# Layout of x, first products on two row halves, and the early blocks of a four-layer graph kernel

**Profile.** One profiled execution on the slowest core, in us unless ns is written; L12 is line 12 of the kernel. 1 busy time (PEld: TensorE's weight loads), 2 busy tenths in 40 slices (PEclk: granted clock), 3 DMA queues, 4 the chain that ended last, 5 costly groups with the idle time before them and its releaser, 6 DMA issues.

```text
span 1393.9 us, 13732 instructions
## 1 busy us (share of the span) xinstructions
PE 1356.5 (97%) x5728; PEld 539.6 (39%) x5728; DVE 499.9 (36%) x736; ACT 440.5 (32%) x341; POOL 50.7 (4%) x55
## 2 busy tenths in 40 slices
PE   7999999999999989999999999999999999999997
PEld 5333444332333324444344443333333344434443
DVE  4999877742332221100120100321212532233244
ACT  1110211113335565555466555255562000000000
POOL 0000000010000000000000000000000100000000
PEclk8999999999999999999999999999999999999999
DMA  9999999999999746787478785677859578869990
GB/s 381 421 420 422 422 420 422 421 421 421 422 421 354 262 181 249 259 277 278 168 271 294 256 275 205 220 263 274 296 191 355 185 267 279 289 227 416 421 411 16
DMA packets 65405, 433.92 MB, mean 311 GB/s; under 512 B 12224, under 2 KB 12608, under 8 KB 12736
## 3 DMA queue, kind: packets, MB, share of 16 engines
q1 hardware_dynamic: 60064, 431.73, 80.4%
q10 hardware_dynamic: 5280, 1.31, 0.4%
HBM read 431.71 MB, written 1.31 MB: 311 GB/s over the span
## 4 chain that ended last, share of the span: by engine, by line
PE 87%; DMA 8%; DVE 3%; issue 1%; POOL 1%; SPq 0%; POOLq 0%; DVEq 0%
PE acc L489 38%; PE acc_next L478 25%; PE acc_next L489 16%; DMA slot<-in_A_natural 4%; DMA slot<-in_A_transposed 4%; PE nat L512 3%; PE transposed L463 1%; PE nat L514 1%; PE nat L520 1%; POOL row_rstd L412 1%; PE nat L432 0%; PE transposed L499 0%; PE acc_next L424 0%; DMA par_sb<-in_par 0%; DVE work L540 0%
## 5 line engine op out<-in xcount | busy, mean ns | idle before, releaser
L489 PE MATMUL acc<-slot,features 128*64 128x512 f32 x2784 | 645.6, 603 | 11.9 <-DVE features L549 6.8
L396 ACT ACTIVATE slot<-slot 128x2048 f32<-128x2048 f32 x210 | 395.8, 1906 | 405.6 <-DMA slot<-in_A_transposed 182.4
L478 PE MATMUL acc_next<-slot,features 128*128 128x512 f32 x792 | 344.7, 594 | 0.0
L489 PEld LDWEIGHTS acc<-slot,features 128*64 128x64 f32 x2784 | 193.3, 138 | 390.9 <-issue 363.6
L489 PE MATMUL acc_next<-slot,features 128*64 128x512 f32 x1112 | 261.2, 594 | 0.0
L478 PEld LDWEIGHTS acc_next<-slot,features 128*128 128x128 f32 x792 | 148.8, 190 | 186.7 <-issue 185.1
L622 DVE TENSOR_REDUCE rowsums_then_x3T<-slot 128x4 f32<-128x2048 f32 x85 | 190.0, 2281 | 15.4 <-DMA slot<-in_A_natural 14.6
L633 DVE TENSOR_TENSOR acc_sb<-acc,partial 128x512 f32<-128x512 f32 x47 | 32.5, 691 | 449.6 <-PE acc_next L478 280.8
L489 PEld LDWEIGHTS acc_next<-slot,features 128*64 128x64 f32 x1112 | 78.5, 137 | 155.9 <-issue 152.4
L384 ACT ACTIVATE partial<-transposed 128x512 f32<-128x512 f32 x60 | 35.3, 593 | 204.2 <-PE transposed L463 204.2
L412 POOL TENSOR_TENSOR row_rstd<-row_square_sum,minus_half 128x4 f32<-128x4 f32 x50 | 50.4, 1008 | 1339.8 <-DVE row_square_sum L544 1339.8
(11 more groups left out here) (62 smaller groups left out, 305.2 us busy)
## 6 DMA issues: line engine op xcount, KB each, us to landing
slot<-in_A_transposed SPq DMA_DIRECT2D x325, 1024.0 KB, 6.0
slot<-in_A_natural SPq DMA_DIRECT2D x85, 1024.0 KB, 26.3
out<-features ACTq DMA_DIRECT2D x10, 128.0 KB, 13.5
slot<-in_x SPq DMA_DIRECT2D x1, 1024.0 KB, 5.0
slot<-in_x SPq DMA_DIRECT2D x1, 256.0 KB, 5.6
weights_sb<-in_weights SPq DMA_DIRECT2D x2, 112.0 KB, 5.0
vectors_sb<-in_vecs SPq DMA_DIRECT2D x1, 160.0 KB, 4.6
eye_sb<-in_eye SPq DMA_DIRECT2D x1, 64.0 KB, 5.0
```

Of the source, the lines that this page charges most:

```text
L396: nc.scalar.activation(slot_sb[bufs[dst]["slot"]][:], source[:], ACT.Square).then_inc(squares_done, 1)
L478: last = nc.tensor.matmul(bank[:], feats[:, st["J"] * TC + q, low:low + 2, :].rearrange("p b d -> p (b d)"), a[:, q, :], start=NEXT in fir ...
L489: last = nc.tensor.matmul(bank[half, :], x_op[:, st["J"] * TC + q, :], a[:, q, :], start=part in first and q < 2, stop=ends_here and q >= 2)
```

**Timings so far.**

| what | before |
|---|---|
| time, median of 3 runs (lowest to highest) | 1393.82 us (1391.25 to 1394.16) |
| the profiled execution's own time | 1395.95 us |
| its span | 1393.9 us |
| TensorE matmul (PE) busy | 1356.5 us, 97% |
| DVE, ACT, POOL busy | 499.9, 440.5, 50.7 us |
| loaded by the DMA engines | 433.92 MB, mean 311 GB/s |
| chain that ended last, by engine | PE 87%, DMA 8%, DVE 3%, issue 1%, POOL 1% |

**Computes.**

```python
# layer 0: u for rows 0..2047 (users), i for the other 3072 (items)
u = par_u[0] * par_u[1] * (diag_u[:, None] * x_u @ W_u) + x_u
i = par_i[0] * par_i[1] * (diag_i[:, None] * x_i @ W_i) + x_i
e = concatenate([u, i])
h = adj @ (adj.T @ e)
x = _layernorm(x + layernorm(h) * gamma + beta + x)
# layer 1
y = x
for W, b in ((W0, b0), (W1, b1), (W2, b2)):
    y = (adj * adj) @ y @ W.T + b
x = _layernorm(x + y)
# layer 2
x = _layernorm(x + 1.0 - 0.1 * x - 0.01 * sum(x * (adj @ x), axis=1))
# layer 3
neigh = (adj @ x) / (sum(adj, axis=1) + 1.0)
x = _layernorm(x + concatenate([x, neigh]) @ W.T)
```

**Patch.** x is loaded a second time, laid out transposed by the host: the columns of the lower 2560 rows on partitions 0 to 63, those of the upper 2560 rows on partitions 64 to 127 (1.31 MB). The 40 transposes and ten ACT copies are gone, and the 40 products alternate between the two halves of the partitions, in six groups of tiles. Block steps of sweep 0 wait for the groups of e that they read, and row 0 takes its blocks in another order. The small inputs move to ACT's queue, the copy of x into the features comes after e, and the loads into slots 16 and 17 wait for that copy. Row 1 has the early blocks 3 and 4 too: their second loads fall away, 32 transposes come in, and their step for sweep 1 is done in sweep 0.

```diff
--- before.py
+++ after.py
@@ -36,7 +36,7 @@
 
 
 
-EARLY = {0: range(0, NC), 1: range(5, NC)}
+EARLY = {0: range(0, NC), 1: range(3, NC)}
 
 
 W_USER, W_ITEM, W_L1_0, W_L1_1, W_L1_2, W_SELF, W_NEIGH = range(7)
@@ -49,6 +49,17 @@
 OPERAND = {0: 0, 1: 2, 2: 0, 3: 1, 4: 2, 5: 1, 6: 0, 7: 2}
 RESIDUAL = {1: 1, 4: 0, 5: 1, 6: 0}
 X_BUF = 1
+
+
+
+HALF = NT // 2
+E_GROUPS = [range(0, 8), range(HALF, HALF + 8), range(8, 16), range(HALF + 8, HALF + 16), range(16, HALF), range(HALF + 16, NT)]
+E_ORDER = [1, 5, 6, 2, 3, 7, 8, 4, 9]
+
+
+def e_groups_of(j):
+
+    return max(g for g, tiles in enumerate(E_GROUPS) for t in range(j * TC, (j + 1) * TC) if t in tiles) + 1
 
 
 def done_early(i, j):
@@ -93,7 +104,7 @@
     early, waiting = {}, []
     for i in range(NC):
         rows = [r for r in EARLY if i in EARLY[r]]
-        natural = [j for j in range(NC) if j not in rows]
+        natural = [j for j in (E_ORDER if i == 0 else range(NC)) if j not in rows]
         starts = {1 + 4 * q: r for q, r in enumerate(rows)}
         turning = []
         for at, j in enumerate(natural):
@@ -179,7 +190,7 @@
     return steps, bufs, turns, ends
 
 
-def layers_kernel(nc, out, Anat, At, x, weights, vecs, diag, par, eye):
+def layers_kernel(nc, out, Anat, At, x, xT, weights, vecs, diag, par, eye):
     f32 = mybir.dt.float32
     ALU = mybir.AluOpType
     ACT = mybir.ActivationFunctionType
@@ -278,7 +289,7 @@
         minus_half = sb("minus_half", [P, TC])
 
 
-        xT_sb = partial[0:D, :, :].rearrange("p c n -> p (c n)")
+        xT_sb = partial[:, 0:HALF * P // C, :].rearrange("p c n -> p (c n)")
         turned_sb = [partial[:, q * TC:(q + 1) * TC, :] for q in range(2)]
         x3T = spare[0:D, :]
 
@@ -288,18 +299,18 @@
 
         nat_halves = [b[:].rearrange("p a t d -> p (a t d)").rearrange("p (t e) -> p t e", t=TC) for b in nat]
         tr = [ps(f"transposed{q}", [P, C]) for q in range(2)]
-        xT_banks = [acc_next[0], acc_next[1], tr[0], tr[1]]
 
         slot_loaded = [sem(f"slot{q}_loaded") for q in range(SLOTS)]
         inputs_loaded = sem("inputs_loaded")
         x_loaded = sem("x_loaded")
-        x_transposed = sem("x_transposed")
-        xT_copied = sem("xT_copied")
+        xT_loaded = [sem(f"xT_loaded{h}") for h in range(2)]
+        weights_loaded = sem("weights_loaded")
         steps_done = sem("steps_done")
         squares_done = sem("squares_done")
         rowsums_done = sem("rowsums_done")
         dense_done = sem("dense_done")
         e_ready = sem("e_ready")
+        x_copied = sem("x_copied")
         acc_copied = sem("acc_copied")
         partial_saved = sem("partial_saved")
         projected = sem("projected")
@@ -313,7 +324,7 @@
         x3T_copied = sem("x3T_copied")
         dve_step = sem("dve_step")
         out_stored = sem("out_stored")
-        N_INPUTS = 6
+        N_INPUTS = 4
 
         def bcast4(ap):
 
@@ -332,22 +343,21 @@
             part, rows = x_parts[first >= BLOCK // D]
             return part[:, first - rows.start:end - rows.start, :]
 
-        dense_banks = [acc[0][:], acc[1][:], nat[0][:].rearrange("p a t d -> p (a t d)"),
-                       nat[1][:].rearrange("p a t d -> p (a t d)"), acc_next[0][:]]
+        nat_banks = [b[:].rearrange("p a t d -> p (a t d)") for b in nat]
+
+        dense_banks = [acc[0][:], acc[1][:], nat_banks[0], nat_banks[1], acc_next[0][:], acc_next[1][:]]
 
         block = ctx.enter_context(nc.Block())
 
         @block.sync
         def _(sp):
 
+            sp.dma_start(w_sb[0:D], weights).then_inc(weights_loaded, 16)
+            sp.dma_start(w_sb[D:P], weights).then_inc(weights_loaded, 16)
+            for h in range(2):
+                sp.dma_start(xT_sb[:, h * HALF * D:(h + 1) * HALF * D], xT[:, h * HALF * D:(h + 1) * HALF * D]).then_inc(xT_loaded[h], 16)
             for part, rows in x_parts:
                 sp.dma_start(part, x[:, rows, :]).then_inc(x_loaded, 16)
-            sp.dma_start(eye_sb[:], eye).then_inc(inputs_loaded, 16)
-            sp.dma_start(w_sb[0:D], weights).then_inc(inputs_loaded, 16)
-            sp.dma_start(w_sb[D:P], weights).then_inc(inputs_loaded, 16)
-            sp.dma_start(v_sb[:], vecs).then_inc(inputs_loaded, 16)
-            sp.dma_start(dg_sb[:], diag).then_inc(inputs_loaded, 16)
-            sp.dma_start(par_sb[:], par).then_inc(inputs_loaded, 16)
             for k, b in enumerate(bufs):
                 if b["kind"] != "load":
                     continue
@@ -358,17 +368,17 @@
                         sp.wait_ge(rowsums_done, rowsum_of_buf[b["before"]] + 1)
                 elif b["slot"] in X_SLOTS:
 
-                    sp.wait_ge(e_ready, NT // 8)
+                    sp.wait_ge(x_copied, 2)
                 source = Anat if b["s"] == 0 else At
                 sp.dma_start(slot_sb[b["slot"]][:], source[b["I"], b["J"]]).then_inc(slot_loaded[b["slot"]], 16)
 
         @block.scalar
         def _(act):
 
-            for g in range(NT // 8):
-                for h in range(2):
-                    act.wait_ge(x_transposed, 2 * g + h + 1)
-                    nc.scalar.copy(xT_sb[:, (2 * g + h) * C:(2 * g + h + 1) * C], xT_banks[(2 * g + h) % 4][0:D, :]).then_inc(xT_copied, 1)
+            act.dma_start(dg_sb[:], diag).then_inc(inputs_loaded, 16)
+            act.dma_start(par_sb[:], par).then_inc(inputs_loaded, 16)
+            act.dma_start(eye_sb[:], eye).then_inc(inputs_loaded, 16)
+            act.dma_start(v_sb[:], vecs).then_inc(inputs_loaded, 16)
 
             for t in range(len(turns)):
                 if t >= 2:
@@ -414,27 +424,24 @@
         @block.tensor
         def _(pe):
 
+            pe.wait_ge(weights_loaded, 32)
+            for q in range(HALF):
+
+                if q in (0, HALF // 2):
+                    pe.wait_ge(xT_loaded[0 if q == 0 else 1], 16)
+                for h in range(2):
+                    t = h * HALF + q
+                    g = 2 * (q // 8) + h
+                    w = W_USER if t < USERS // P else W_ITEM
+                    part = slice(h * D, h * D + D)
+                    last = nc.tensor.matmul(dense_banks[g][:, q % 8 * D:q % 8 * D + D], xT_sb[part, q * P:(q + 1) * P],
+                                            w_sb[part, w, :], start=True, stop=True)
+                    if t == E_GROUPS[g][-1]:
+                        last.then_inc(dense_done, 1)
+
+
             pe.wait_ge(inputs_loaded, 16 * N_INPUTS)
-            pe.wait_ge(x_loaded, 32)
-            for c in range(NC):
-                if c >= 4:
-
-                    pe.wait_ge(xT_copied, c - 3)
-                for q in range(TC):
-                    last = nc.tensor.transpose(xT_banks[c % 4][0:D, q * P:(q + 1) * P], x_tiles(c * TC + q, c * TC + q + 1)[:, 0, :], eye_sb[:])
-                last.then_inc(x_transposed, 1)
-            for g in range(NT // 8):
-
-                pe.wait_ge(xT_copied, 2 * g + 2)
-                for q in range(8):
-                    t = 8 * g + q
-                    w = W_USER if t < USERS // P else W_ITEM
-                    last = nc.tensor.matmul(dense_banks[g][:, q * D:(q + 1) * D], xT_sb[:, t * P:(t + 1) * P],
-                                            w_sb[0:D, w, :], start=True, stop=True)
-                last.then_inc(dense_done, 1)
-
-
-            pe.wait_ge(e_ready, NT // 8)
+            e_known = 0
             known = 0
             for k, st in enumerate(steps):
                 s, n, part = st["sweep"], st["n"], st["part"]
@@ -443,6 +450,9 @@
                 if needs(st) + 1 > known:
                     known = needs(st) + 1
                     pe.wait_ge(x_ready, known)
+                if s == 0 and part == THIS and e_groups_of(st["J"]) > e_known:
+                    e_known = e_groups_of(st["J"])
+                    pe.wait_ge(e_ready, e_known)
                 if st["source"] == "turned":
                     pe.wait_ge(turn_row_copied, (st["turn"] + 1) * TC)
                     a = turned_sb[st["turn"] % 2]
@@ -597,21 +607,28 @@
                 dve.wait_ge(x_ready, n + 1)
 
 
-            dve.wait_ge(x_loaded, 32)
-            for part, rows in x_parts:
-                link(V.tensor_copy(feat[X_BUF][:, rows, :], part))
             dve.wait_ge(inputs_loaded, 16 * N_INPUTS)
             link(V.tensor_tensor(pp_sb[:], par_sb[:, 0:4:2], par_sb[:, 1:4:2], ALU.mult))
             UT = USERS // P
             link(V.tensor_scalar(dg_sb[:, 0:UT], dg_sb[:, 0:UT], pp_sb[:, 0:1], None, ALU.mult))
             link(V.tensor_scalar(dg_sb[:, UT:NT], dg_sb[:, UT:NT], pp_sb[:, 1:2], None, ALU.mult))
-            for g in range(NT // 8):
-                rows = slice(8 * g, 8 * g + 8)
-                bank = dense_banks[g].rearrange("p (t d) -> p t d", d=D)
+            dve.wait_ge(x_loaded, 32)
+            for g, tiles in enumerate(E_GROUPS):
+
+                rows = slice(tiles[0], tiles[-1] + 1)
+                bank = dense_banks[g].rearrange("p (t d) -> p t d", d=D)[:, 0:len(tiles), :]
```

(19 more changed lines are left out.)

**Effect.** The edit hardly moved the run time (+0.18%).

The changed kernel took 1396.8 us (median of 20 runs, 1391.9 to 1400.05), the kernel before 1394.43 us in the same runs (1391.21 to 1396.45). The ratio is 1.0018, with a 95% interval of 1.0009 to 1.0026: 2.5 us slower. The forecast was 1.2 us faster. A ratio here is taken over all runs and can differ a little from the quotient of the two medians.

The account below looks back on a forecast made before the run. The prediction took transfers to bound the kernel up to 344.5 us, with TensorE close behind. It summed 1393.8 - 1.9 (0.79 MB fewer queued bytes) + 0.7 (slower queue start) = 1392.6 us, range 1389.6 to 1395.8.

Parts of the forecast that it names:

- a slower first window: First 5 us, 218 GB/s before: small weights lead the queue, so the engines fill later; estimated 0.7 us slower.
- the load at 344.5 us: Last load in the chain: bytes queued ahead of it set the time; 0.79 MB less gives 1.9 us less.
- the path: Up to 344.5 us: runs through loads; TensorE, about 8 us ahead, can't overtake its blocks and waits at the full queue.
- the time behind 344.5 us: Rest of the kernel after that load: nothing changes, and TensorE hardly waits for a transfer.
- The early start: Sweep 0: first block step begins near 18 us instead of 30.1; TensorE then meets the full queue earlier and waits.
- some 4 us: Sweep 0: cost of 32 more transposes on TensorE, leaving it about 8 us ahead.
- a lead of 12 us: Start of sweep 0: first block step moves from 30.1 us to near 18 us, before the added transposes are counted.
- the 3.5 us that the prediction read from it: TensorE's transfer waits after its late start, 2.5 + 1.0 us: at most 3.5 us could be gained before TensorE alone binds.
- The term for the added bytes: Load queue: the transposed x adds 1.31 MB, 3.1 us if counted without the two saved blocks.
- The rival that the prediction named: Binding load precedes the two saved blocks; only 1.31 MB (3.1 us) and 0.7 us count: 1397.6 us; slower, chance 0.16.

**Why the prediction was wrong.**

**What it said.** The forecast was 1392.6 us. It held that the loads set the pace up to 344.5 us, that TensorE's earlier start would be lost in waits for them, that 2.1 MB less and 1.31 MB more in the queue together with a slower first window make 1.2 us less, and that TensorE's own work ahead of the load at 344.5 us does not count, because it is some 8 us ahead of its blocks.

**The main cause: a gap at the boundary of sweeps 0 and 1 that the sum did not have.** With the two new early blocks, row 1 of sweep 1 has four block steps instead of six. A row's projection is the short TensorE work that closes it. That of row 1 can't start before DVE has normalized row 0 and written row 1's sums out, and DVE finishes that at 288.0 us, 10.8 us after row 0's projection began. Six steps took 10.5 us and, with the 0.6 us of the projection, just hid it; four take 7.1 us. TensorE stood still for 3.18 us, and then one block step took 3.37 us where 1.9 is usual, with the granted clock at 0.92 and 0.91 in the two stretches of 10 us. With only that projection moved three block steps later the wait was 0.73 us and the clock stayed at 1.00. The time fell to 1393.86 us, 0.9987 (0.9976 to 0.9998) of the kernel before, 4.3 us less than the changed kernel by the two ratios and 3.9 us less at that spot by the two traces. The same edit to the kernel before made no difference (1.0005, 0.9994 to 1.0016). Without the gap the change is 1.8 us faster, near the 1.2 us of the forecast, and the gap turned it into 2.5 us slower.

**The step that failed** is the path. The prediction put TensorE some 8 us ahead and said that what counts is the bytes ahead of the load at 344.5 us, so TensorE's own work and waits up to there had no term in the sum. In its place the runs showed that no load holds TensorE after 121.8 us, that TensorE is 7.5 us behind the kernel before at row 5 of sweep 0, and that the gap of 3.18 us and the slow block step behind it (1.5 us more than usual), at 285 to 292 us, went into the time in full. The two steps that left row 1 were not looked at for what they covered. What the prediction said of the time behind 344.5 us, that nothing changes there, held: from 355 us to the start of sweep 6 the difference stays between 3.9 and 4.1 us.

**The early start was lost to loads, but not in the way forecast.** Row 0 of sweep 0 came 9.3 us earlier, row 1 6.2, row 2 3.0 us earlier, and row 3 1.0 us later. The DMA engines deliver a row in 24.8 us and TensorE had done it in 21.7, so the lead shrank by 3.1 us a row and stood at 3.0 us when the first of the new transposes came, in row 3. Where the kernel before had 3.5 us of waits for loads in all, the changed one had 9.2 us, the last of them ending at 121.8 us.

**What set the pace after that was misjudged.** The forecast kept the load at 344.5 us as the one that binds. It does not bind any more: from 121.8 us on TensorE waits for no load. In the kernel with the early blocks alone, which waits for no load at all there, rows 3, 4 and 5 of sweep 0 took 24.0, 25.7 and 25.7 us where the kernel before took 21.7, 21.7 and 24.2: 8.0 us more, for the transposes of two blocks (2.35 us each with the slower starts behind them) and the two block steps (1.7 us each) that were moved here from sweep 1. The forecast had the transposes as "some 4 us", a little low (4.7 us), left the two steps out, and set them against a lead of 12 us of which 3.0 us were left. With 2.2 us of waits for loads in rows 3 and 4 on top, the changed kernel was 7.5 us behind the kernel before at row 5. By the end of sweep 0 it had made up 1.1 us, and the rest in sweep 1: two steps fewer give 3.4 us, and rows 3 and 4 of sweep 1 took 46.1 us instead of 50.0 for the same block steps, as the kernel before waited for loads there. The list of waits shows only 2.5 us of these 3.9, so the 3.5 us that the prediction read from it for the whole stretch were too low a bound on what can be gained. That the total without the gap still came out near the forecast is luck: the sum went by bytes, and the time then went by TensorE's work.

**The term for the added bytes was right, the one for the first window too large.** The change without the new early blocks took 1398.25 us, 1.0023 (1.0013 to 1.0033) of the kernel before, and was 3.5 us late at row 4 of sweep 1, where 1.31 MB at 421 GB/s give 3.1. The estimate of 0.7 us for the first 5 us does not come out: the changed kernel moved 133 GB/s instead of 218 there, which is 1.0 us, but 402 instead of 339 in the next 5 us, which gives 0.7 us back. The prediction had the queue full at 420 GB/s from 5 us on and did not see that room. So the new start as a whole loses by itself, though the block steps of this kernel start 14.2 us earlier (at 15.96 us instead of 30.14).

**The two halves do not add.** The new start alone costs 3.2 us, the early blocks alone 3.1 us (1.0022, 1.0011 to 1.0033), both together 2.5 us. Read from the traces, the first makes the loads late (17.1 us of waits for them up to 500 us), and the second gives TensorE the pace (no wait for a load at all), so that together each removes part of what the other one costs. The gap of 3.18 us stands in both kernels that have the early blocks and the projection in its old place.

**The rival that the prediction named** was slower by a load that binds ahead of the two saved blocks, at 1397.6 us. Its time is close to the measured 1396.8 us and its mechanism half true: the last load that TensorE waits for does land ahead of them, at 121.8 us. But the changed kernel with only the projection moved waits for loads in the same rows (9.6 us) and is faster than the kernel before, so this is not what made the change slower.

**On the clock.** After the wait of 3.18 us at the boundary the granted clock fell in the changed kernel (0.92 from 280 to 290 us, block step 3.37 us) and stayed at 1.00 in the kernel with the early blocks alone, after an equal wait (block step 1.94 us). The Trainium skill, TensorE: Matmul & The Clock Gate, Part 1, says that an idle TensorE is gated to half its clock and that activity releases it; the slow block step behind the wait agrees, and the second kernel shows that such a wait does not always bring it about. About 1.5 us of the gap's price hangs on this; how often the clock falls there was not measured.

**What stays open.** In the changed kernel's profile the first products began at 8.8 us; in the kernel without the new early blocks they began at 7.2 us and in the one with the later projection at 7.0 us. The loads that TensorE waits for in row 0 landed some 2 us later too, though the DMA engines had moved nearly the same by 35 us (13.2 and 13.3 MB). A difference of 1.6 us runs from row 3 of sweep 0 on, beside the 3.9 us of the gap; why the loads landed later, and how often, was not tried. The profiled execution took 1398.43 us, 1.6 us above the median. The profile's final difference to the kernel before, 2.6 us, is smaller than the 4.1 us at the start of sweep 6, because the clock was at 0.83 from 1336 to 1346 us in the kernel before and at 1.00 in the changed one. Of the six other profiles three have 0.83 there and three 1.00, so this looks like chance and not like an effect of the change.

**What to carry to other kernels.**

When a change takes work out of a stage, ask what that work was covering: here two block steps of 1.7 us helped to hide the normalization of the row before with 0.2 us to spare, and a projection bound to the end of its row turned their removal into a wait of 3.2 us. Compare kernels by landmarks that all of them have (here each row's projection) and read off in which row a lead is lost or a delay arises; the total of the waits does not show it. Where two engines need nearly the same time for a stage, price a change on both: whichever is relieved, the other takes over the pace.

**What the runs showed of the hardware.**

Where 1.31 MB were loaded into 64 partitions (64 to 127), 244 to 259 GB/s were moved with the DMA engines' busy share at 1.02 to 1.08. Where the changed kernel loaded 1.31 MB into all 128 partitions, it was 402 to 424 GB/s at a share of 1.02: here a full share went with two rates. The Trainium skill, SBUF — State Buffer, Door 1: The DMA port swizzle, says that partitions 64 to 127 reach only 8 of the 16 ports on which DMA bandwidth depends. The windows agree: half of 421 GB/s would be 211, and they are a little above it. That other loads in the same windows make up the rest is an assumption, and no run loads the same bytes into partitions 0 to 63.
